# Two routed feed-forwards that gather rows by a list of tokens instead of scattering them into slots

## The chip, the cores and the metric

One core of one Trainium2 chip. The metric is the device time of one execution in microseconds (us). Engines: PE (TensorE, matmuls), PEld (its weight loads), DVE (VectorE), ACT (ScalarE), POOL (GpSimd) and SP (SyncE, which here only issues DMAs). All data are float32.

## The reference

A two-layer block over x of 64 batches x 32 tokens x 256 channels (2048 tokens in all). Each layer is x = x + cross(LN(x), ctx), x = x + self(LN(x)), x = x + ffn(LN(x)). The change touches the two feed-forwards:

```python
# layer 0: top-1 of 32 experts, hidden size 64, ReLU after both products
logits = x @ router_w.T + router_b
# layer 1: top-2 of 8 experts, hidden size 1024
probs = softmax(x @ gate_w.T); topw, sel = top_k(probs, 2); topw /= sum(topw)
gu = einsum('th,efh->etf', x, gate_up_w); gate, up = split(gu)
expert_out = einsum('etf,ehf->eth', up * gelu(gate), down_w)
out = einsum('eth,te->th', expert_out, combine)
```

Both are computed for chosen experts alone: the tokens are sorted by expert into tiles of 128 rows, each tile belonging to one expert. Tiles that are not full hold pads.

## The kernel before

The phases stand one after another, each in a block of its own: load; L0 cross and self attention over 4 passes of 512 tokens (`small_attentions`, names `L_`); L0 router and L0 experts (`routed_ffn0`, names `L0fr_`, `L0fe_`); L1 cross-attention over 257 context rows, 8 passes of 256 tokens with 8 batches each (`cross_attention`, `L1x_`); L1 self-attention (`L_` again); L1 router and L1 experts (`routed_ffn1`, `L1fr_`, `L1fe_`). Between two blocks all engines meet at a barrier (L63). Each engine has its own instruction list, written out by hand in order; semaphores tie them. A helper `step` on DVE makes each small operation wait for the last.

**L0 router.** DVE takes LayerNorm moments in three groups, ACT normalizes into XN (L1014), PE turns XN and makes logits (L892), DVE takes the maximum and a one-hot, PE counts ranks with a triangular and an all-ones matrix (L900, L901), DVE accumulates counts per expert (`counted`, L944). After the fourth pass DVE finds the first tile of each expert (L982 to L992) and the slot of every token (L994 to L999), then the expert of each tile (L1001 to L1005). SP has filled `x_slots0`, a DRAM array of 48 tiles x 128 rows, with zeros (L870) and loads all expert weights (L873). POOL scatters XN by slot with 16 indirect DMAs (L1044), one for each 128 tokens, and the block ends when they have landed.

**L0 experts.** 24 pairs of tiles. SP loads a pair (L1079); PE turns it (L1095), DVE copies it to SBUF (L1148) and copies the first weights of the next pair (L1141), PE makes hidden (L1110) and output (L1119), ACT applies ReLU (L1183, L1191), POOL scatters the 48 output tiles to token rows in DRAM (L1202), pads going to spare rows. Then SP loads the rows back (L1085) and DVE adds them to x in four operations (L1174). A split of the next phase's key weights in two parts (ACT L1193, DVE L1169) stands between.

**L1 cross-attention.** In a batch POOL subtracts the last context row (L1690), makes the low parts (L1683, L1674), DVE takes maxima and probabilities, PE scores, transposes and mixes. LayerNorm of the next pass is taken in the middle of a pass.

**L1 router.** As in L0, with top-2 and in two LayerNorm groups of 4 and 12 tiles. SP loads the weights of 7 of the 8 experts (3 MB each); the router's tables lie in the space of the eighth. During L1 self-attention SP filled `x_slots` (20.8 MB, L1750) with zeros and stored x to the output rows. POOL scatters each pass as soon as its slots are known, 32 indirect DMAs in all (L2030), of rows of 260 values: the 256 of x, two weights, an expert and the token's row.

**L1 experts.** 39 tiles, double buffered. SP reads the tile's place from a table and loads it (L2081), PE turns (L2094), gate and up (L2104), transposes hidden (L2114), down (L2127); POOL adds the result to the output rows with an accumulating indirect DMA (L2175).

Of the kernel before, what the change touches and what calls it, by code (L numbers as in the profile page):

```python
# [16 lines left out]
F32 = mybir.dt.float32  # L17
# [7 lines left out]
P = 128  # L25
# [199 lines left out]
def small_attentions(nc, tag, X, g, dram, over_heads, layers, x_rest=None, slots=None, tables_of_next=None, cross_weights=None):  # L225
# [13 lines left out]
    with ExitStack() as ctx:  # L239
# [43 lines left out]
        ZR = sb("zeros", [P, 4 * XE1]) if slots is not None else None  # L283
# [503 lines left out]
XE = D + 1  # L787


class RouterTables:  # L790


    def __init__(self, sem, region, dram):
# [3 lines left out]
        self.thresholds, self.pads = a.sb("thresholds", [P, TILES]), a.sb("pad_rows", [P, TILES0])  # L797
        self.tile_no = a.sb("tile_no", [1, TILES0])
        self.xn = a.sb("xn", [P, TILES, XE])
# [4 lines left out]
                      (self.thresholds[:, :], dram["thresholds"]), (self.pads[:, :], dram["pad_rows"]),  # L804
                      (self.tile_no[:, :], dram["tile_no0"]), (self.xn[:, :, D:XE], dram["row_no"].unsqueeze(2))]
# [7 lines left out]
def routed_ffn0(nc, tag, X, g, dram, nxt, pre):  # L813
# [5 lines left out]
    with ExitStack() as ctx:  # L819
        a = Scope(nc, ctx, tag)  # L820
        sb, ps, sem = a.sb, a.ps, a.sem
        xs = nc.dram_tensor("x_slots0", (TILES0 * P, XE), F32, kind="Internal").ap()
        ys = nc.dram_tensor("y_rows0", (1 + TOK + TILES0 * P, D), F32, kind="Internal").ap()
        XN = pre.xn
        W0 = sb("w_experts", [P, NE0, FW])
        POS = sb("slots", [P, TILES], U32)
        E32 = sb("tile_expert", [1, TILES0], U32)
        PAD = pre.pads
        HT = [sb(f"hidden_t{i}", [H0 + 1, 2, P]) for i in range(2)]
        s_zf, s_z, s_sc, s_one = sem("slots_zeroed"), sem("zeros"), sem("rows_scattered"), sem("ones_made")  # L830
        s_w0 = sem("experts_loaded")

        with ExitStack() as ctx2:
            a2 = Scope(nc, ctx2, tag + "r")
            RW, RB, IOTA, TRI, TH, TN = pre.router, pre.bias, pre.iota, pre.before, pre.thresholds, pre.tile_no
            ONE = a2.sb("ones", [P, P])
            ZR = a2.sb("zeros", [P, XE])
            XT = [a2.sb(f"xt{i}", [P, KT, CH]) for i in range(2)]
            LG = a2.sb("logits", [P, TPC, NE0])
            M8 = a2.sb("max8", [P, TPC, 8])  # L840
            I8 = a2.sb("idx8", [P, TPC, 8], U32)
            IF = a2.sb("idx", [P, TPC])
            OH = a2.sb("onehot", [P, TILES, NE0])
            CP = a2.sb("counted", [P, TILES + 1, NE0])
# [21 lines left out]
            with nc.Block() as block:  # L866
# [10 lines left out]
                def _(pe):  # L877
# [28 lines left out]
                    for c in range(PASSES):  # L906
                        logits(c)
                        if c + 1 < PASSES:
                            turn(c + 1)
                        if c > 0:  # L910
                            ranks(c - 1)
# [1429 lines left out]
```

## Time and profile before

| | us |
|---|---|
| median of 3 runs (1811.32 to 1815.54) | 1811.53 |
| the profiled execution | 1807.29 |
| its span, first to last instruction | 1805.2 |
| L0 router, until its last scatter has ended | 243.7 to 302.5 |
| L0 experts, from the first turn to the last addition to x | 309.1 to 390.1 |
| L1 cross-attention | 391.4 to 1115.6 |
| L1 self-attention | 1116.9 to 1249.2 |
| L1 router, until its last scatter has ended | 1250.7 to 1309.9 |
| L1 experts, from the first turn | 1321.9 to 1805 |

The span is the profile's own; the difference of 2.1 us to the execution's time lies around it. A timeline row gives start, duration, engine, line, operation, output and inputs, and in brackets how long the engine was idle before and what ended that.

### The profile page before, as it was taken

The page shows a single profiled execution, that of the slowest core. Times are in us where ns is not written, and L with a number is a line of the kernel's source. Part 1 is how long each engine was busy: PE and PEld are TensorE (multiplying, and loading weights), DVE is VectorE, ACT ScalarE, POOL GpSimd, SP SyncE. Part 2 cuts the span into 40 slices and gives each one's busy share as a digit, 9 for nine tenths or more (in the row PEclk, how much of TensorE's full clock was granted, in tenths as well). Part 3 has the DMA queues.
Part 4 walks back from the last instruction along what each step waited for, and adds up shares of the span by engine and source line. Part 5 has one row for each costly group of instructions (what it writes and reads, how often), then busy time and mean ns, then how long its engine had stood idle before and what let it go on. Part 6 is the DMA issues. An engine that isn't in the chain of part 4 may idle for free. (4 is left out here: it accounts for less than half of the span.)

```text
span 1805.2 us, 35953 instructions
## 1 busy us (share of the span) xinstructions
PE 1547.3 (86%) x12206; PEld 1139.4 (63%) x12207; DVE 940.4 (52%) x2564; ACT 753.5 (42%) x1668; POOL 601.3 (33%) x589
## 2 busy tenths in 40 slices
PE   5999761948999999999999997795469999999997
PEld 3655551837888878787878785464335665566554
DVE  2578753537575757676757573576412222222222
ACT  4664430436666666666666663552111111111111
POOL 3467513744333334342424241453601111111111
PEclk9999965969999999999999998896579999999999
DMA  7000056632222122121212121933941111111110
GB/s 228 27 3 2 2 146 226 196 117 73 60 59 59 58 58 63 53 67 50 73 44 73 44 74 32 386 116 124 400 173 24 21 23 21 23 21 23 20 23 12
DMA packets 118824, 148.91 MB, mean 82 GB/s; under 512 B 18754, under 2 KB 106946, under 8 KB 116674
## 3 DMA queue, kind: packets, MB, share of 16 engines
q1 hardware_dynamic: 108498, 129.74, 23.2%
q0 software_dynamic: 10224, 17.78, 4.3%
q8 instruction: 67, 1.10, 0.2%
q14 instruction: 35, 0.29, 0.1%
HBM read 99.88 MB, written 47.61 MB: 82 GB/s over the span
## 5 line engine op out<-in xcount | busy, mean ns | idle before, releaser
L1342 PE MATMUL L1x_pS<-L1x_ctx_t_parts,L1x_queries_to_context 128*128 128x258 f32 x1536 | 212.0, 288 | 13.2 <-DVE L1x_probs L1575 12.2
L1342 PEld LDWEIGHTS L1x_pS<-L1x_ctx_t_parts,L1x_queries_to_context 128*128 128x128 f32 x1536 | 197.2, 191 | 19.4 <-DVE L1x_probs L1575 8.5
L1342 PE MATMUL L1x_pM<-L1x_qt_parts,L1x_ctx_parts 128*128 128x512 f32 x768 | 196.5, 404 | 14.2 <-DVE L1x_qt_parts L1564 12.6
L1683 POOL TENSOR_TENSOR L1x_ctx_t_parts<-L1x_ctx_t,L1x_ctx_t_parts 128x514 fp32r<-128x514 f32 x64 | 76.6, 1197 | 388.4 <-ACT L1x_ctx_t_parts L1641 388.4
L2175 POOL DMA_INDIRECT out<-L1fe_y,L1fe_rows x39 | 60.6, 1555 | 428.0 <-DVE L1fe_y L2223 406.6
L2157 ACT ACTIVATE all_x<-L1fe_pG 128x512 f32<-128x512 f32 x78 | 46.6, 597 | 336.7 <-PE L1fe_pG L2104 336.7
L1342 PEld LDWEIGHTS L1x_pM<-L1x_qt_parts,L1x_ctx_parts 128*128 128x128 f32 x768 | 140.2, 188 | 54.5 <-DVE L1x_qt_parts L1564 17.6
L1654 ACT ACTIVATE L1x_pS<-L1x_pS,L1x_neg_max 128x257 f32<-128x257 f32 x256 | 114.8, 449 | 100.7 <-DVE L1x_neg_max L1557 94.5
L2127 PE MATMUL L1fe_pY<-L1f_w_experts,all_x 128*128 x624 | 144.9, 385 | 9.3 <-ACT all_x L2165 9.2
L2104 PE MATMUL L1fe_pG<-L1f_w_experts,all_x 128*128 x312 | 148.6, 599 | 1.2 <-DVE all_x L2185 1.2
L2104 PE MATMUL L1fe_pU<-L1f_w_experts,all_x 128*128 x312 | 149.4, 601 | 0.1
L2216 DVE COPY all_x<-L1fe_pH 128x512 f32<-128x512 f32 x39 | 27.0, 692 | 226.1 <-PE L1fe_pH L2114 226.1
L2127 PEld LDWEIGHTS L1fe_pY<-L1f_w_experts,all_x 128*128 128x128 f32 x624 | 115.3, 190 | 32.5 <-issue 18.4
L1564 DVE TENSOR_TENSOR L1x_qt_parts<-L1x_pA,L1x_qt_parts 128x512 fp32r<-128x512 f32 x128 | 87.1, 686 | 72.6 <-ACT L1x_qt_parts L1613 72.6
L1557 DVE TENSOR_REDUCE L1x_neg_max<-L1x_pS 128x1 f32<-128x257 f32 x256 | 106.1, 419 | 26.8 <-PE L1x_pS L1342 26.8
L1575 DVE TENSOR_SCALAR L1x_probs<-L1x_pS,L1x_recips 128x256 f32<-128x256 f32 x256 | 112.2, 480 | 5.3 <-DVE L1x_recips L1571 0.5
L2104 PEld LDWEIGHTS L1fe_pU<-L1f_w_experts,all_x 128*128 128x128 f32 x312 | 57.4, 191 | 80.3 <-issue 79.5
L1674 POOL TENSOR_TENSOR L1x_ctx_parts<-L1x_ctx,L1x_ctx_parts 128x512 fp32r<-128x512 f32 x64 | 81.7, 1277 | 51.6 <-ACT L1x_ctx_parts L1647 51.6
L2104 PEld LDWEIGHTS L1fe_pG<-L1f_w_experts,all_x 128*128 128x128 f32 x312 | 59.6, 192 | 60.5 <-issue 58.6
L725 POOL TENSOR_TENSOR L_s<-L_s,L_mx 128x512 f32<-128x512 f32 x48 | 53.1, 1123 | 118.6 <-DVE L_mx L587 118.2
L1515 DVE SCALAR_TENSOR_TENSOR L1x_queries_to_context<-L1x_pS,L1x_queries_to_context 128x256 fp32r<-128x256 f32 x160 | 57.1, 417 | 62.8 <-ACT L1x_queries_to_context L1599 61.9
L1690 POOL TENSOR_TENSOR L1x_ctx<-L1x_ctx,L1x_ctx_last_rows 128x512 f32<-128x512 f32 x64 | 82.5, 1289 | 0.0
(257 smaller groups left out, 2909.8 us busy)
## 6 DMA issues: line engine op xcount, KB each, us to landing
x_slots<-L_zeros SPq DMA_DIRECT2D x1, 20800.0 KB, 56.0
L1x_ctx_t<-in_ctxT SPq DMA_DIRECT2D x64, 257.0 KB, 2.7
L1x_ctx<-in_ctx SPq DMA_DIRECT2D x64, 256.0 KB, 2.7
L1f_w_experts<-in_ffn_gu SPq DMA_DIRECT2D x8, 2048.0 KB, 20.1
L1x_ctx_last_rows<-in_ctx_last SPq DMA_DIRECT2D x64, 128.0 KB
L1f_w_experts<-in_ffn_d SPq DMA_DIRECT2D x8, 1024.0 KB, 17.3
x_slots<-L0fr_zeros SPq DMA_DIRECT2D x1, 6168.0 KB, 27.6
L0fe_xs<-x_slots SPq DMA_DIRECT2D x24, 257.0 KB, 3.1
```

Of the source, the lines that this page charges most:

```text
L1342: mm = nc.tensor.matmul(out, lhs(x), rhs(y), start=(first and n == 0), stop=(last and n == len(PARTS) - 1))
L1515: ins = nc.vector.scalar_tensor_tensor(out=Gr[:, 1, m, :, h * L:(h + 1) * L], in0=src, scalar=XD ** -0.5, in1=Gr[:, 0, m, :, h * L:(h + 1) ...
L1557: nc.vector.tensor_reduce(NM[:, i, t:t + 1], pS[t][:, 0:SK], AX.X, ALU.max, negate=True).then_inc(s_nm, 1)
L1564: nc.vector.tensor_tensor(PTr[:, 1, k, :], pA[k][:, :], PTr[:, 0, k, :].bitcast(F32), ALU.subtract).then_inc(s_plo, 1)
L1575: nc.vector.tensor_scalar(PRv[:, i, t, :], pS[t][:, 0:KT * P], RC[:, i, t:t + 1], None, ALU.mult).then_inc(s_p, 1)
L1654: nc.scalar.activation(pS[t][:, 0:SK], pS[t][:, 0:SK], ACT.Exp, bias=NM[:, i, t:t + 1], accum_out=SM[:, i, t:t + 1]).then_inc(s_e, 1)
L1674: nc.gpsimd.tensor_tensor(CXr[:, i, 1], CX[:, i, :, :], CXr[:, i, 0].bitcast(F32), ALU.subtract).then_inc(s_cxl, 1)
L1683: nc.gpsimd.tensor_tensor(CTr[:, i, 1, :, 0:SK], CT[:, :, :], CTr[:, i, 0, :, 0:SK].bitcast(F32), ALU.subtract).then_inc(s_ctl, 1)
L1690: nc.gpsimd.tensor_tensor(CX[:, i, :, :], CX[:, i, :, :], CL[:, i, :].unsqueeze(1).to_broadcast([P, KT, D]), ALU.subtract).then_inc(s_cxd, 1)
L2104: mm = nc.tensor.matmul(bank[n][:, :], XST[:, i, k, :], W[:, bass.ds(e * WE + (k * 2 * F1 + off + n * 512), 512)], start=(k == 0), stop=(k ...
L2127: mm = nc.tensor.matmul(pY[:, :], HT[:, f, :], W[:, bass.ds(e * WE + (GU + f * D), D)], start=(f == 0), stop=(f == FT1 - 1))
L2175: pool.indirect_dma_start(out, bass.IndirectOffsetOnAxis(ap=ID[:, t:t + 1], axis=0), Y[:, t % 2, :], None, bounds_check=P + TOK - 1, oob_i ...
```

## The change

L0 and L1 alike: instead of a scatter into zeroed slots, the normalized rows are stored once, in order of tokens, in DRAM (`x_rows0`, `x_rows`, row 0 being zeros), and a list token_of_slot[128, tiles] says which row each slot takes. The rank of a token within its expert is split by DVE into a tile (HI) and a row (LO). POOL makes for each 128 tokens a matrix OHP[token, row] that holds the token's number at its row, DVE makes OHT[token, tile]; PE sums OHP.T x OHT over all tokens (16 matmuls in L0, 32 in L1). Slots that no token takes come out as 0, the zero row. DVE copies the list out of PSUM as integers, and POOL gathers each tile of 128 rows with an indirect DMA.

In L0 router and experts become one block. SP no longer loads pairs; POOL issues 48 gathers. SP stores the outputs by slot, in order (24 DMAs), instead of POOL's 48 scatters; the load of y and its four additions are gone, and cross-attention gathers y for 256 tokens at a time through the table of slots (16 gathers on POOL, 8 additions on DVE): the first ahead of its LayerNorm, one more in each batch of the first pass. The split of the key weights goes ahead of the first tile.

In L1 the fill of 20.8 MB becomes one row; the router's LayerNorm has three groups; four experts' weights are loaded in the router and four behind its first gathers; POOL issues 39 gathers, two in the router and later ones about two tiles ahead of use. Accumulating scatters stay.

```diff
-                    sp.wait_ge(s_z, 1)
-                    sp.dma_start(xs.rearrange("(t p) d -> p t d", p=P),
-                                 ZR[:, :].unsqueeze(1).to_broadcast([P, TILES0, XE])).then_inc(s_zf, 16)
...
+                sp.dma_start(xr[0:1, :], ZR[:, :]).then_inc(s_xd, 16)
+                rows = xr[1:1 + TOK, :].rearrange("(t p) d -> p t d", p=P)
+                for c in range(PASSES):
+                    sp.wait_ge(s_xn, c * TPC + TPC)
+                    sp.dma_start(rows[:, own(c), :], XN[:, own(c), :]).then_inc(s_xd, 16)
+                for u in range(N):
+                    sp.wait_ge(s_ye, u + 1)
+                    sp.dma_start(ys[2 * u * P:(2 * u + 2) * P, :].rearrange("(j p) d -> p j d", p=P), Y[u % YB][:, :, :]
+                                 ).then_inc(s_ys[u % YB], 16)
...
+                def token_list():
+
+                    for t in range(TILES):
+                        pe.wait_ge(s_oht, 1 if t < TILES - TPC else 2)
+                        pe.wait_ge(s_ohp, t + 1)
+                        mm = nc.tensor.matmul(pI[:, 0:TILES0], OHP[:, t, :], OHT[:, t, :], start=(t == 0),
+                                              stop=(t == TILES - 1))
+                    mm.then_inc(s_li, 1)
...
+                def own_rank(c):
+
+                    dve.wait_ge(s_rd, c + 1)
+                    step(nc.vector.tensor_tensor(SX[:, own(c), :], RK[:, own(c), :], OH[:, own(c), :], ALU.mult))
+                    step(nc.vector.tensor_reduce(RO[:, own(c)], SX[:, own(c), :], AX.X, ALU.add))
                     step(nc.vector.tensor_tensor(
+                        GH[:, own(c), :], RO[:, own(c)].unsqueeze(2).to_broadcast([P, TPC, TILES - 1]),
+                        TH[:, 1:TILES].unsqueeze(1).to_broadcast([P, TPC, TILES - 1]), ALU.is_ge))
+                    step(nc.vector.tensor_reduce(HI[:, own(c)], GH[:, own(c), :], AX.X, ALU.add))
+                    nc.vector.scalar_tensor_tensor(out=LO[:, own(c)], in0=HI[:, own(c)], scalar=-float(P),
+                                                   in1=RO[:, own(c)], op0=ALU.mult, op1=ALU.add).then_inc(s_lo, 1)
...
+                for c in range(PASSES):
+                    route(c)
+                    if c > 0:
+                        counted(c - 1)
+                        own_rank(c - 1)
+                counted(PASSES - 1)
...
+                step(nc.vector.tensor_tensor(TX[:, :, :], first.unsqueeze(1).to_broadcast([P, TILES, NE0]), OH[:, :, :],
+                                             ALU.mult))
+                step(nc.vector.tensor_reduce(T0[:, :], TX[:, :, :], AX.X, ALU.add))
+                tiles_onehot(0, TILES - TPC)
+                own_rank(PASSES - 1)
+                tiles_onehot(TILES - TPC, TILES)
+                step(nc.vector.tensor_tensor(
+                    GE[0:1, :, :], TN[0:1, :].unsqueeze(2).to_broadcast([1, TILES0, NE0 - 1]),
+                    TB[0:1, 5, 1:NE0].unsqueeze(1).to_broadcast([1, TILES0, NE0 - 1]), ALU.is_ge))
+                dve.wait_ge(s_li, 1)
+                nc.vector.tensor_copy(ID[:, :], pI[:, 0:TILES0]).then_inc(s_id, 1)
+                step(nc.vector.tensor_reduce(EF[:, :], GE[:, :, :], AX.X, ALU.add))
...
+                dve.wait_ge(nxt.wk_split, 1)
+                nc.vector.tensor_tensor(nxt.wk_parts[:, 1, :, :], nxt.wk, nxt.wk_parts[:, 0, :, :].bitcast(F32),
+                                        ALU.subtract).then_inc(nxt.wk_split, 1)
...
+                        nc.gpsimd.tensor_scalar(OHP[:, t, :], pre.rows[:, :], LO[:, t:t + 1], pre.row_no[:, t:t + 1],
+                                                ALU.is_equal, ALU.mult).then_inc(s_ohp, 1)
+                pool.wait_ge(s_xd, 16 * (PASSES + 1))
+                pool.wait_ge(s_id, 1)
+                for t in range(TILES0):
+                    u, j = t // 2, t % 2
+                    if j == 0 and u >= PB:
+                        pool.wait_ge(s_t, u - PB + 1)
+                    pool.indirect_dma_start(XS[u % PB][:, j, :], None, xr,
+                                            bass.IndirectOffsetOnAxis(ap=ID[:, t:t + 1], axis=0)
+                                            ).then_inc(s_xs[u % PB], 16)
```

In cross-attention (POOL's `gather_y(b + 1)` stands between the shift of a batch and the low part of the next), and in L1:

```diff
+                        if is_first(c) and b > 0:
+                            add_y(b)
                         if nxt is not None and b == AHEAD - 2:
+                            if is_first(c):
+                                dve.wait_ge(s_ya, nxt + 1)
                             layer_norm_moments(nc, dve, X, nxt, s, ln, XTP)
...
+                        if is_first(c) and b + 1 < XB:
+                            gather_y(b + 1)
...
+                def gather_y(n):
+
+                    wait(pool, s_ya, n - NY + 1)
+                    for t in range(XTP):
+                        pool.indirect_dma_start(YR[:, n % NY, t, :], None, w.y_slots,
+                                                bass.IndirectOffsetOnAxis(ap=w.slots[:, n * XTP + t:n * XTP + t + 1], axis=0)
+                                                ).then_inc(s_yr[n % NY], 16)
...
-                    for e in range(NE1 - 1):
+                    for e in range(EARLY):
                         load_expert(sp, e)
+                    rows = xr[1:1 + TOK, :].rearrange("(t p) d -> p t d", p=P)
+                    for c in range(PASSES):
+                        sp.wait_ge(s_xn, c * TPC + TPC)
+                        sp.wait_ge(s_wt, c + 1)
+                        sp.dma_start(rows[:, own(c), :], XP[:, own(c), :]).then_inc(s_xd, 16)
...
+                    pool.wait_ge(pre.zeroed, 32)
+                    pool.wait_ge(s_xd, 16 * PASSES)
+                    pool.wait_ge(s_id, 1)
+                    for t in range(2):
+                        gather(pool, t)
...
+                    sp.wait_ge(s_xs[1], 16)
+                    for e in range(EARLY, NE1):
+                        load_expert(sp, e)
...
+                    def next_rows(t):
+                        pool.wait_ge(s_t, t - 1)
+                        pool.wait_ge(s_ws, t - 1)
+                        gather(pool, t)
+
+                    for t in (2, 3):
+                        next_rows(t)
                     for t in range(NT_):
+                        if t + 4 < NT_:
+                            next_rows(t + 4)
                         pool.wait_ge(s_ye, t + 1)
```

## Rows read from the trace of the kernel before

**Rows 1.** The page: busy time per engine; TensorE clock in 40 slices, tenths.
```profile
PE 1547.3 (86%) x12206; PEld 1139.4 (63%) x12207; DVE 940.4 (52%) x2564; ACT 753.5 (42%) x1668; POOL 601.3 (33%) x589
...
PEclk9999965969999999999999998896579999999999
```

**Rows 2.** Windows: PE, PEld, DVE, ACT, POOL busy; clock; DMA share; GB/s.
```profile
1289.00:1309.90 20.90, 0.00 (x0) 0.00 (x0) 3.53 (x16) 0.00 (x0) 16.01 (x17) 0.50 1.04 404
```

**Rows 3.** Timeline, first router: start, us, engine, line, out<-in [idle before, releaser].
```profile
257.75 3.62 PE L892 MATMUL L0fr_pL<-L1w_mixed_context,L0fr_xt 128*128 128x32 f32 x16 [1.16 <-ACT L0fr_xt L1021]
...
266.30 0.29 DVE L926 TENSOR_TENSOR L0fr_logits<-L0fr_pL,L1w_mixed_context 128x128 f32<-128x128 f32 x1 [1.10 <-PE L0fr_pL L892]
...
270.34 0.29 DVE L926 TENSOR_TENSOR L0fr_logits<-L0fr_pL,L1w_mixed_context 128x128 f32<-128x128 f32 x1 [0.45 <-PE L0fr_pL L892]
...
275.36 0.66 DVE L982 TENSOR_TENSOR L0fr_more_than<-L0fr_counted,L1w_mixed_context 128x480 f32<-128x480 f32 x1
...
279.14 0.69 DVE L997 TENSOR_TENSOR L0fr_slot_masked<-L0fr_rank_of,L0fr_onehot 128x512 f32<-128x512 f32 x1
...
280.67 1.69 DVE L1001 TENSOR_TENSOR L0fr_tile_past<-L1w_mixed_context,L0fr_first_tile 1x1488 f32<-1x1488 f32 x1
281.66 1.76 POOL L1044 DMA_INDIRECT x_slots<-L1w_mixed_context,L0f_slots  x1 [25.81 <-DVE L0f_slots L999]
```

**Rows 4.** Line L1044, scatters of the first router: count, ns min/median/max; landing.
```profile
L1044 POOL DMA_INDIRECT x_slots<-L1w_mixed_context,L0f_slots x16: 965/969/1756, 281.7 to 301.6; - x16
...
DMA to landing us min/median/max: 2.4/2.7/6.0
```

**Rows 5.** Timeline, start of the first experts.
```profile
309.08 1.94 PE L1095 MATMUL L0fe_pX<-all_ident,L0fe_xs 128*128 128x128 f32 x8 [34.97 <-DMA L0fe_xs<-x_slots]
```

**Rows 6.** Timeline, end of the first experts, start of cross-attention.
```profile
365.94 0.60 PE L1095 MATMUL L0fe_pX<-all_ident,L0fe_xs 128*128 128x128 f32 x4
...
372.01 0.60 ACT L1191 ACTIVATE L0fe_y<-L0fe_pY 128x512 f32<-128x512 f32 x1 [0.68 <-PE L0fe_pY L1119]
...
374.43 2.29 DVE L1169 TENSOR_TENSOR L1w_wk_parts<-L1w_mixed_context,L1w_wk_parts 128x2048 fp32r<-128x2048 f32 x1 [6.89 <-ACT L1w_wk_parts L1193]
375.39 2.17 POOL L1202 DMA_INDIRECT y_rows<-L0fe_y,L0fe_rows  x1 [0.30 <-issue]
...
388.84 1.23 DVE L1174 TENSOR_TENSOR all_x<-all_x,L1w_mixed_context 128x1024 f32<-128x1024 f32 x1 [0.23 <-DMA L1w_mixed_context<-y_rows]
...
391.38 0.75 DVE L144 BATCH_NORM_STATS2 L1x_ln_stats<-all_x 128x6 f32<-128x256 f32 x2 [1.32 <-PEq L63]
```

**Rows 7.** Line L1202, scatters of the first experts.
```profile
L1202 POOL DMA_INDIRECT y_rows<-L0fe_y,L0fe_rows x48: 963/970/2170, 316.7 to 377.9; - x48
```

**Rows 8.** Line L2175, accumulating scatters of the second experts.
```profile
L2175 POOL DMA_INDIRECT out<-L1fe_y,L1fe_rows x39: 1550/1554/1607, 1347.5 to 1797.0; - x39
```

**Rows 9.** DMA issues: count, KB each, us from issue to landing.
```profile
x_slots<-L_zeros SPq DMA_DIRECT2D x1, 20800.0 KB, 56.0
...
L_L1a_bo<-in_L1a_bo SPq DMA_DIRECT2D x1, 128.0 KB, 4.0
```

**Rows 10.** Timeline, cross-attention, one batch.
```profile
445.12 1.20 POOL L1683 TENSOR_TENSOR L1x_ctx_t_parts<-L1x_ctx_t,L1x_ctx_t_parts 128x514 fp32r<-128x514 f32 x1 [2.33 <-ACT L1x_ctx_t_parts L1641]
...
450.27 3.04 PE L1342 MATMUL L1x_pM<-L1x_qt_parts,L1x_ctx_parts 128*128 128x512 f32 x12 [0.67 <-DVE L1x_qt_parts L1564]
```

**Rows 11.** Timeline, second router and the first tile behind it.
```profile
1282.95 0.19 DVE L1901 COPY L1f_w_experts<-L1fr_pL 128x32 f32<-128x32 f32 x1 [0.98 <-PE L1fr_pL L1856]
...
1287.92 0.35 DVE L1944 CAST L1f_slots<-L1f_w_experts 128x8 uint32<-128x8 f32 x1
...
1321.89 0.69 PE L2094 MATMUL L1fe_pX<-all_ident,all_x 128*128 128x128 f32 x2 [35.71 <-DMA all_x<-x_slots]
```

**Rows 12.** Line L2030, scatters of the second router; landing.
```profile
L2030 POOL DMA_INDIRECT x_slots<-all_x,L1f_slots x32: 956/960/1076, 1269.6 to 1308.9; - x32
...
DMA to landing us min/median/max: 5.6/6.3/6.8
```

More of the change, by code:

```diff
@@ L282, in small_attentions @@
         OT = sb("o_t", [P, KT, CH])
-        ZR = sb("zeros", [P, 4 * XE1]) if slots is not None else None
+        ZR = sb("zeros", [P, XE1]) if slots is not None else None
         ln = layer_norm_buffers(a)
@@ new lines, in routed_ffn0 @@
+        ONE = sb("ones", [P, P])
+        ZR = sb("zeros", [1, D])
+        XTR = [sb(f"xt_routed{i}", [P, KT, CH]) for i in range(2)]
+        LG = sb("logits", [P, TPC, NE0])
+        M8 = sb("max8", [P, TPC, 8])
+        I8 = sb("idx8", [P, TPC, 8], U32)
+        IF = sb("idx", [P, TPC])
+        OH = sb("onehot", [P, TILES, NE0])
+        CP = sb("counted", [P, TILES + 1, NE0])
+        RK = sb("rank_of", [P, TILES, NE0])
+        SX = sb("rank_masked", [P, TILES, NE0])
+        RO = sb("own_rank", [P, TILES])
@@ new lines, in routed_ffn0 @@
+        s_lo, s_ohp, s_oht, s_li = sem("rank_rows"), sem("row_onehots"), sem("tile_onehots"), sem("list")
+        s_id, s_e, s_pos = sem("tokens_known"), sem("experts_known"), sem("slots_known")
+        s_xs = [sem(f"rows_gathered{i}") for i in range(PB)]
+        s_wc = sem("first_weights_copied")
+        s_ys = [sem(f"y_stored{i}") for i in range(YB)]
+        s_t, s_te, s_h, s_hr = sem("x_transposed"), sem("xt_ready"), sem("hidden"), sem("hidden_ready")
+        s_y, s_ye = sem("y_projected"), sem("y_ready")
@@ L1865, in ranks, with token_list @@
                                          ).then_inc(s_rk, 1)
+                    def token_list():
+                        for i in range(TOP):
+                            pe.wait_ge(s_oht, i + 1)
+                            for t in range(TILES):
+                                pe.wait_ge(s_ohp, TOP * t + i + 1)
+                                mm = nc.tensor.matmul(pT[0][0][:, 0:SLOT_TILES], OHP[:, i, t, :], OHT[:, i, t, :],
+                                                      start=(i == 0 and t == 0), stop=(i == TOP - 1 and t == TILES - 1))
+                        mm.then_inc(s_li, 1)
                     pe.wait_ge(pre.loaded, pre.all_loaded)
@@ new lines, in _ @@
+                    for n in range(3):
+                        d = 1 << n
+                        nc.vector.tensor_copy(TB[:, n + 1, 0:d], TB[:, n, 0:d])
+                        step(nc.vector.tensor_tensor(TB[:, n + 1, d:NE1], TB[:, n, d:NE1], TB[:, n, 0:NE1 - d],
+                                                     ALU.add))
+                    first = TB[:, 3, :]
+                    for i in range(TOP):
+                        ins = nc.vector.tensor_tensor(TX[:, i], first.unsqueeze(1).to_broadcast([P, TILES, NE1]),
+                                                      OH[:, i], ALU.mult)
```

787 lines of the change are left out of this document (373 added, 414 removed).

## The prediction

> **What bounds the kernel now.** I read the page first: PE is busy for 1547 of 1805.2 us, and in the slices in which it is not, its clock digit falls to 5 or 6 [rows 1]. Those slices are the two routers and the ends beside them, so the change works where PE idles, and every microsecond taken off the chain there comes off the end: the phases are joined by barriers, and the reader can add them up. Then the windows: from 1289.0 to 1309.9 PE does nothing and POOL is the only engine that works (16.01 us), at the 1.2 GHz clock (0.50 in its row) [rows 2]. In the timeline of the first router the list of slots is ready at 280.7 and PE's first turn is at 309.08 [rows 3, 5]: between them stand 16 scatters at a pitch of 1.27 us (0.97 each and 0.30 between), their landing, a barrier and a load. Behind the experts stand the scatters' lag, the load back and four additions: last output at 372.61, cross-attention at 391.38 [rows 6].
>
> **The change, part 1: first router to the first gather.** DVE gains an own rank in each pass: two operations on 128x128 (0.29 as the 128x128 row, 0.32 with the gap) [rows 3], two on 128x60 and a small one (0.2 each; the smallest row is 0.19 [rows 11]): 1.2 us. Three of them stand in the pass loop, 3.6 us, where DVE had waited 1.10 us before the third pass and 0.45 before the fourth [rows 3]: about 1.9 exposed, with a shorter wait behind. From 275.36 to the list of slots 5.4 us stay, less the rank addition (0.69, as the other 512-column operation [rows 3]) and the cast of 0.2: 281.8. Then the tile one-hot of 12 tiles (576 columns, by the 480 columns at 0.66: 0.8, and a 0.2 addition), the fourth own rank 1.2, four more tiles 0.5, and the tile_past operation, 1.69 as before but now ahead of the list: 286.2. POOL's last four OHP run beside it. No row shows one; 128 columns are at least 0.2 (nothing costs less) and at most the 1.20 of 514 columns [rows 10]; scaled by columns 0.3, I take 0.4: 1.6 us. PE's matmuls are like the 16 of 3.62 us, 0.226 each at 1.2 GHz [rows 3]: 12 run early, 4 behind each OHP. Both are hidden by the 1.69. List copy 0.2, and POOL starts 0.9 later, as it did after the cast: first gather at 287.3. What a gather costs on POOL is in no row. Ends: 0.97 as the plain scatters [rows 4, 7] and 1.55 as the accumulating ones [rows 8]; I take 0.97, since both are plain copies of 128 rows of 1 KB. Second gather issued at 288.6, landed 2.7 us after its issue as the median scatter [rows 4]: PE turns at 291.3 instead of 309.08, 17.8 earlier. The zero fill of the slots goes too, worth nothing: POOL waited for the slots until 281.66, not for it.
>
> DVE meanwhile does tile experts (1.7), casts (0.7), the key subtraction (2.29) and the first weights (1.0), done at 292, beside PE's turn. The subtraction costs something else: in the trace the scatter that starts at 375.39 inside it took 2.17 us and not 0.97, until 0.84 behind its end; the first scatter of the router took 1.76 inside the 1.69 us operation [rows 6, 3]. So one gather is held for 1.2 us.
> The Trainium skill's SBUF — State Buffer, section "Who interferes with whom", says that GpSimd is shut out while VectorE holds the shared ports, with two SBUF inputs or in a 2-port mode that copies can enter. On the first the trace agrees (2.17); on copies it does not, see the rivals.
>
> **Part 2: first experts.** Before, PE took 23 pairs in 56.9 us, 2.47 each [rows 5, 6]. Now POOL issues 2 gathers for each, 2.54. Gather 48 is issued at 287.3 + 47 x 1.27 + 1.2 = 348.2 and landed at 350.9; PE turned that pair at 365.94. Its output came 6.7 later with a backlog, now 5.4: 356.3. The store lands 2.7 later, taken as the scatters [rows 4], 359.0, and a barrier takes 1.3 (390.07 to 391.38 before [rows 6]): 360.3. Two gathers of y, second issued 1.3 later, landed at 364.3, addition of 512 columns 0.65 (half of 1.23 [rows 6]): LayerNorm at 365.0 instead of 391.38, **26.4 us earlier**. The store of XN (2 MB) is queued behind 6 MB of weights on SP but has 20 us.
>
> **Part 3: first pass of cross-attention.** Seven additions of 0.65 on DVE and 14 gathers on POOL. POOL idled 2.33 just where they stand, and 0.85 later [rows 10], against 2.54: the low part comes 0.3 late and is used several us after. DVE is nearer to the path: in the batch with the LayerNorm moments (1.1 us of extra work) PE waited 0.67 us for DVE [rows 10]. By this ratio 0.65 costs 0.35: **2.5 us lost** (ends 0 and 4.6, all seven bare).
>
> **Part 4: second router.** The third LayerNorm group lets PE turn the second pass 0.9 earlier; I carry this to the last pass: 1282.05 instead of 1282.95 [rows 11]. The old cast is 5.0 later; the split of the rank adds 1.0 (the splits in earlier passes fit in DVE's wait of 0.98 a pass [rows 11]): rows known at 1288.1. DVE then needs 3.9 us to the first tile one-hot (128x624 is 0.86; the log-step sum, three small steps, replaces eight of 0.2), 1292.0. POOL's eight OHP end at 1291.3. PE's 32 matmuls, at 1.2 GHz, are 7.2 us [rows 3]: 1299.2; at 2.4 GHz 3.6 less. Copy and POOL's start 1.1, two gathers 2.3: 1302.6; barrier 1.4, PE turns at 1304.3 instead of 1321.89: **17.6 us earlier**. What went: 13 scatters behind the last slots (1308.9 last start), a landing under the weights' traffic of 6.3 [rows 12], and the load of the first tile. The four late experts are 12.6 MB; at 404 GB/s [rows 2] 31 us, and the fifth tile starts 47 us behind the first (39 additions in 449.5 us: 11.8 a tile [rows 8]): hidden. If it were not, each us late would show. Later gathers are issued two tiles, 23 us, ahead, and stand on POOL before the accumulating scatter, 1.3 us in a tile of 11.8: hidden.
>
> **Part 5: fills.** The fill of 20.8 MB took 56 us of all DMA engines [rows 9] in L1 self-attention, whose operands were in SBUF; the stores behind it waited for x, not for it. Nothing.
>
> **Sum.** -26.4 + 2.5 - 17.6 = -41.5. From the profiled execution's 1807.29: 1765.8. The median of the runs shown, 1811.53, lies 4.2 above that execution: 1770.0. I say **1770**.
>
> **The rivals.**
> - *A gather costs POOL what an accumulating scatter does*, 1.55 [rows 8]. For: like that one it does more than a fixed source and a computed row. Against: the plain scatter builds the same 128 descriptors. 48 gathers x 0.58 = 28 in part 2, and 1 in part 3: 1799. Chance 0.11.
> - *The lists cost more than I count*: DVE and POOL now work beside each other on SBUF in both routers, and each OHP can be held by a DVE operation or hold one, as 1.76 and 2.17 were. 40 operations at 0.25 each: 10 us, 1780. Chance 0.10.
> - *DVE's weight copies hold the gathers.* The mechanism of the 2.17 row for each of the 48 copies of 0.23 us: 11 us, 1781. Against: 48 scatters ran beside the same copies at a median of 0.970 [rows 7]. Chance 0.02. It is the skill's rule (same page and section) applied to copies.
> - *Slower*: the pads. Of the 6144 slots of the first experts 4096 are pads, and every gather reads row 0 for them, some 85 of its 128 rows. If reads of one DRAM row stand in line, the gather and not POOL sets the pace of the pairs. It decides from 1.27 + 41/48 = 2.1 us a gather; at 3.0 us it costs 83: 1853. Against: the bias row of 1 KB read for 128 partitions landed in 4.0 us, queued among others [rows 9]. Chance 0.03.
> - *The idle time moves*: the barrier behind the second router, or the late weights, hold the first tiles, and half of the 17.6 stays: 1779. Chance 0.05.
>
> **How the numbers follow.** Forecast 0.69 (its own range 1762 to 1778: part 3's ends, PE's clock in part 4, OHP's ends). With the cases at 1779 to 1781, and short of the 1799 one, 1760 to 1788 holds 0.8. About 0.3% (5.4 us) is what a measurement tells from no change; every case but the slower rival lies further below than that, and one part in a hundred is left to what I have not seen: faster 0.95, same 0.01, slower 0.04.
>
> **What would show it.** Right: POOL's gathers in the first experts at 0.97 and a 1.27 pitch from about 287; PE's first turn near 291; cross-attention's moments near 365; its first pass 2 to 3 us longer; in the second router 32 matmuls in about 7 us and a first turn some 17 us earlier relative to the phase's start; tiles at 11.8 us after. Wrong: a gather longer than 1.3, PE waiting for gathers in more than a few pairs, a batch of the first pass over 7.5 us, PE waiting for an expert's weights at tile 4 to 7.

## The result, and the profile after

| | before | after | forecast |
|---|---|---|---|
| median, us | 1813.0 (4 runs, 1811.3 to 1815.5) | 1788.8 (4 runs, 1787.5 to 1791.3) | 1770 |
| ratio to before | | 0.9876, 95% interval 0.9859 to 0.9893 | 0.977 |
| profiled execution, span | 1807.29, 1805.2 | 1789.11, 1787.2 | 1765.8 |

The kernel is 24 us faster by the medians and 18.2 by the two profiled executions. The forecast was 41.5, and the time lies just above my range. The phases are joined by barriers, so the loss can be placed; the moments of the cross-attention, for one, start at 391.38 before [rows 6] and at 385.42 after, and its last addition to x starts at 1115.14 before and 1112.53 after and takes 0.42.

| stage of the profiled executions, us | before | forecast | after |
|---|---|---|---|
| start to PE's first turn of the first experts | 309.08 | 291.3 | 299.89 |
| from there to the cross-attention's moments | 82.30 | 73.7 | 85.53 |
| moments to the end of the cross-attention's last addition | 724.18 | 726.7 | 727.53 |
| from there to POOL's first memset of the second router (L1 self-attention) | 135.17 | 135.2 | 131.32 |
| memset to PE's first turn of the second experts | 71.16 | 53.6 | 62.88 |
| first turn to the end | 483.31 | 483.3 | 480.05 |

The page of the changed kernel, its lines that answer to [rows 1]:

```profile
PE 1572.3 (88%) x12302; PEld 1163.8 (65%) x12303; DVE 946.7 (53%) x2563; ACT 752.6 (42%) x1668; POOL 649.2 (36%) x647
...
PEclk9999955989999999999999999797589999999999
```

PE is busy for 25 us more, 21 of them in the two lists; the low clock digits stand where they stood.

The timeline of the changed kernel's first router and the start of its experts (start, us, engine, line, out<-in, count, idle time before and what ended it), which answers to [rows 3, 5]:

```profile
270.12 3.62 PE L927 MATMUL L0f_bank<-L1w_mixed_context,L0f_xt_routed 128*128 128x32 f32 x16 [0.31 <-ACT L0f_xt_routed L1159]
273.79 0.29 DVE L1015 TENSOR_TENSOR L0f_logits<-L0f_bank,L1w_mixed_context 128x128 f32<-128x128 f32 x1 [1.41 <-PE L0f_bank L927]
279.87 0.70 DVE L1106 TENSOR_TENSOR L0f_more_than<-L0f_counted,L1w_mixed_context 128x480 f32<-128x480 f32 x1
285.45 7.06 PE L943 MATMUL L0f_bank<-L0f_tile_onehot,L0f_row_onehot 128*128 128x48 f32 x32 [7.85 <-DVE L0f_tile_onehot L1052]
286.71 4.82 POOL L1199 TENSOR_SCALAR L0f_row_onehot<-L1w_mixed_context,L0f_rank_row 128x128 f32<-128x128 f32 x4 [4.66 <-DVE L0f_rank_row L1046]
287.02 1.69 DVE L1124 TENSOR_TENSOR L0f_tile_past<-L1w_mixed_context,L0f_first_tile 1x1488 f32<-1x1488 f32 x1
292.61 0.21 DVE L1128 CAST L0f_token_of_slot<-L0f_bank 128x48 uint32<-128x48 f32 x1 [3.90 <-PE L0f_bank L943]
293.73 1.23 POOL L1207 DMA_INDIRECT L0f_xs<-x_rows,L0f_token_of_slot  x1 [2.19 <-DVE L0f_token_of_slot L1128]
294.83 2.28 DVE L1136 TENSOR_TENSOR L1w_wk_parts<-L1w_mixed_context,L1w_wk_parts 128x2048 fp32r<-128x2048 f32 x1
295.25 2.70 POOL L1207 DMA_INDIRECT L0f_xs<-x_rows,L0f_token_of_slot  x1 [0.30 <-issue]
299.89 1.09 PE L952 MATMUL L0f_bank<-all_ident,L0f_xs 128*128 128x128 f32 x4 [7.39 <-DMA L0f_xs<-x_rows,L0f_token_of_slot]
```

The list has 16 matmuls in the code and x32 in the trace: one float32 matmul is two instructions. POOL's row one-hots take 0.79 each (four in 3.11 to 3.21 in the earlier passes), and the last four 4.82, with the 1488-element comparison beside them. The list is known at 292.61, not at 286.4.

The gathers of the first experts by their line (count, ns min/median/max; then from issue to landing, us), and the timeline of the last pairs:

```profile
L1207 POOL DMA_INDIRECT L0f_xs<-x_rows,L0f_token_of_slot x48: 942/946/2698, 293.7 to 354.5; - x48
...
DMA to landing us min/median/max: 2.9/4.1/13.9
```

```profile
342.99 0.60 PE L952 MATMUL L0f_bank<-all_ident,L0f_xs 128*128 128x128 f32 x4
345.51 0.60 PE L952 MATMUL L0f_bank<-all_ident,L0f_xs 128*128 128x128 f32 x4
...
357.54 0.66 PE L952 MATMUL L0f_bank<-all_ident,L0f_xs 128*128 128x128 f32 x4 [1.43 <-DMA L0f_xs<-x_rows,L0f_token_of_slot]
361.09 0.66 PE L952 MATMUL L0f_bank<-all_ident,L0f_xs 128*128 128x128 f32 x4 [0.78 <-DMA L0f_xs<-x_rows,L0f_token_of_slot]
364.94 0.65 PE L952 MATMUL L0f_bank<-all_ident,L0f_xs 128*128 128x128 f32 x4 [0.77 <-DMA L0f_xs<-x_rows,L0f_token_of_slot]
368.50 0.66 PE L952 MATMUL L0f_bank<-all_ident,L0f_xs 128*128 128x128 f32 x4 [0.53 <-DMA L0f_xs<-x_rows,L0f_token_of_slot]
```

POOL issues at 0.946 and a pitch of 1.25, as forecast, and up to 345.51 the pairs turn 2.52 apart; PE is busy for 20.58 of the 21 us from 320 to 341, so its own work is as long as POOL's two issues. Then they turn 3.8 apart ((368.50 - 345.51) / 6) and PE waits for the transfers: the last gather is issued at 354.54, and its pair turns 14.0 us later.

The second router in the same view, which answers to [rows 11]:

```profile
1244.27 0.11 POOL L2102 MEMSET L1f_w_experts<- 128x16 f32 x1 [14.06 <-POOLq L63]
...
1276.72 13.61 POOL L2112 TENSOR_SCALAR L1f_w_experts<-L1s_rows,L1f_w_experts,L1s_row_no 128x128 f32<-128x128 f32 x16 [0.40 <-DVE L1f_w_experts L2012]
...
1287.09 13.88 PE L1922 MATMUL L1fr_pT<-L1f_w_experts 128*128 128x39 f32 x64 [6.87 <-DVE L1f_w_experts L2051]
...
1301.00 0.20 DVE L2061 CAST L1f_token_of_slot<-L1fr_pT 128x39 uint32<-128x39 f32 x1 [12.04 <-PE L1fr_pT L1922]
...
1307.15 0.66 PE L2170 MATMUL L1fe_pX<-all_ident,all_x 128*128 128x128 f32 x2 [6.18 <-PEq L63]
```

The 32 matmuls of this list are 64 instructions and 13.88 us, at a granted clock of 0.50 (1.2 GHz); POOL's one-hots were done at 1290.33 and PE worked on to 1300.97.

### The profile page after: what moved, and what is told of

Read it like the earlier page. It is cut to its first block and busy times, and to the rows that moved or that the text cites. A ratio compares the mean times of both kernels' runs of the same rounds, so it can differ in the third digit from the quotient of the medians.

```text
span 1787.2 us, 35858 instructions
## 1 busy us (share of the span) xinstructions
PE 1572.3 (88%) x12302; PEld 1163.8 (65%) x12303; DVE 946.7 (53%) x2563; ACT 752.6 (42%) x1668; POOL 649.2 (36%) x647
## 5 line engine op out<-in xcount | busy, mean ns | idle before, releaser
L1816 POOL DMA_INDIRECT all_x<-x_rows,L1f_token_of_slot x39 | 38.4, 985 | 273.2 <-DVE L1fe_slot_weight L2280 253.5
```

## The experiments

Eight kernels: the changed kernel with one edit each, or, where it says so, with several. Whole times spread by 3 to 12 us between the executions of one kernel, as much as most effects, so each is read from its own stage, in distances inside one execution.

**Pads spread over rows.**

```diff
-    nc.vector.tensor_copy(ID, pI[:, 0:TILES0])
+    PD = (pI == 0) * row_no        # scalar_tensor_tensor; row_no = own token row, t of 16
+    ID = PD + pI                   # tensor_tensor
```

> Edit: in the first feed-forward the pads of the list no longer all name row 0; a pad at row p of its tile names the token row of that partition, so that the 128 reads of a tile of pads go to 128 different rows (what a pad's row holds is used by nothing that leaves the kernel). One more small operation on DVE ahead of the first gather, an estimate of 0.2 us from the list copy's 0.21. Theory 1 (the pads read one and the same row of DRAM, and their transfers fall behind the issue): the gap between the last gather's issue (354.54 in the changed kernel) and the transposes of its pair (368.50) falls from 14.0 us to the 4 to 5 us that a gather's landing takes at its median of 4.1; the run comes out 8 to 10 us below the changed kernel's 1788.8, near 1779. Theory 2 (the stores of the y rows and the gathers share the DMA engines, whichever rows are read): the share of DMA stays at 0.96 to 0.99 from 340 to 370 and the time within 1 us of 1788.8.

Measured: 1778.96 (1775.62 to 1787.31), ratio 0.9845, interval 0.9813 to 0.9877. Its gathers by line, its timeline around the last pair, and the window of the late pairs (busy time of PE, PEld, DVE, ACT, POOL; clock; DMA share; GB/s):

```profile
L1213 POOL DMA_INDIRECT L0f_xs<-x_rows,L0f_token_of_slot x48: 942/947/2704, 290.8 to 351.8; - x48
...
DMA to landing us min/median/max: 2.7/3.1/4.5
```

```profile
351.79 0.95 POOL L1213 DMA_INDIRECT L0f_xs<-x_rows,L0f_token_of_slot  x1 [0.31 <-issue]
...
356.62 0.60 PE L953 MATMUL L0f_bank<-all_ident,L0f_xs 128*128 128x128 f32 x4
...
372.61 0.75 DVE L144 BATCH_NORM_STATS2 L1x_ln_stats<-all_x 128x6 f32<-128x256 f32 x2
```

```profile
338.00:358.00 20.00, 20.00 (x129) 16.20 (x128) 9.65 (x24) 9.71 (x24) 11.39 (x12) 1.00 0.67 193
```

POOL's instructions are the same, the slowest landing falls from 13.9 to 4.5, and the last pair turns 4.83 us after the last issue and not 14.0. PE turns all late pairs 2.52 apart again, and the share of DMA from 338 to 358 is 0.67, where it was 0.97 from 341 to 370 of the changed kernel. Theory 1 holds, 9.1 us; the stores are the same in both kernels, so they alone are not the cause. The 4.83 are not a landing: PE is busy in all of the 20 us, the last pair's row shows no wait, and a landing takes 3.1 at the median. With the pads spread the last pair waits for PE's own work on the pairs ahead of it.

**Pads alone.**

```diff
-    nc.vector.tensor_copy(ID, pI[:, 0:TILES0])
+    nc.vector.tensor_scalar(ID, pI[:, 0:TILES0], 0.0, None, ALU.mult)
```

> Edit: the first list is multiplied by zero, so all 48 gathers of the first feed-forward read row 0 128 times each; the tokens' rows are left out, the work and its order are the same. Theory 1 (reads of one row are served one behind the other, and a tile of pads alone costs 1.9 us: the last pairs of the changed kernel, all pads, turned 3.55 to 4.4 us apart, a mean of 3.8, where POOL issues a pair in 2.5): all 24 pairs turn 3.8 us apart, the last one 23 x 3.8 = 87 us behind the first in place of 68.6, and the time comes to some 1807. Rival (only the stores that run beside, or the end of the stage, slow the last pairs): the pairs turn 2.5 us apart until the last seven, 1789.

Measured, one run: 1815.11. The first pair turned at 300.95, the last at 392.86: 91.9 us. The mean of 4.0 a pair covers three stretches.

```profile
300.95 1.09 PE L952 MATMUL L0f_bank<-all_ident,L0f_xs 128*128 128x128 f32 x4 [8.23 <-DMA L0f_xs<-x_rows,L0f_token_of_slot]
...
311.53 0.66 PE L952 MATMUL L0f_bank<-all_ident,L0f_xs 128*128 128x128 f32 x4 [0.74 <-DMA L0f_xs<-x_rows,L0f_token_of_slot]
...
334.20 0.67 PE L952 MATMUL L0f_bank<-all_ident,L0f_xs 128*128 128x128 f32 x4 [1.41 <-DMA L0f_xs<-x_rows,L0f_token_of_slot]
...
349.76 0.60 ACT L1179 ACTIVATE L0f_y<-L0f_bank 128x512 f32<-128x512 f32 x1 [9.04 <-DMA y_slots<-L0f_y]
...
360.52 0.60 ACT L1179 ACTIVATE L0f_y<-L0f_bank 128x512 f32<-128x512 f32 x1 [9.66 <-DMA y_slots<-L0f_y]
...
372.72 0.60 PE L952 MATMUL L0f_bank<-all_ident,L0f_xs 128*128 128x128 f32 x4
...
392.86 0.60 PE L952 MATMUL L0f_bank<-all_ident,L0f_xs 128*128 128x128 f32 x4
```

In the first ten pairs PE waits for the gathers each time. They turn 3.53 apart ((311.53 - 300.95) / 3) until the first store of y is issued at 311.45, and 3.78 apart ((334.20 - 311.53) / 6) beside the stores. Then the stores stand in line: ACT waits up to 9.66 us for a store's end before it can write the next y, and the next six pairs take 38.5 us, in which PE never waits for a gather. The last eight pairs turn 2.52 apart, out of buffers that filled meanwhile. So the first ten pairs decide for theory 1, and the rival's 2.5 stands only where gathers had been stored up. That the whole came near the expected 87 us is in part luck.

128 reads of one row thus cost 1.8 us, 14 ns each, and 1.9 us with stores beside them. This gives the shape seen before: by the given inputs 33 of the 48 tiles hold tokens, with 2176 pads, 66 in a tile, an estimate of 0.9 us, below POOL's 1.25; the other 15 are pads alone, 1.9. From there the transfers fall behind: 15 x (1.9 - 1.25) = 9.8, against 9.1 measured. The time rose by 8 us more than forecast: 4.9 in the pairs (91.9 against 87), 1.1 ahead of the first turn (0.8 of it between the first gather's issue and the turn, 7.0 us in place of 6.2, since these gathers too now read one row) and 2.7 from the moments to the second router, which is not explained.

**Key subtraction behind the last pair.**

```diff
-    first list, tile experts, (key parts 1) = key - (key parts 0), first_weights(0), pairs
+    first list, tile experts, first_weights(0), pairs, (key parts 1) = key - (key parts 0)
```

> Edit: the subtraction that makes the second part of the key weights (2.28 us of DVE at 294.83, during which a gather took 2.70 us instead of 0.95) runs behind the last pair of the first feed-forward. Theory 1 (late pairs wait for transfers, not for POOL's issue): the third gather is issued 1.8 us earlier and the first pairs turn some 2 us earlier, but the last pair still waits for its transfer; the gain is between 0 and 2 us: 1 us, near 1787.8. Theory 2 (POOL's issue pace sets the end): the whole 1.8 us arrive at the end, and 2.3 us more for the first weight copy that stood behind it: 1785 to 1787.

Measured: 1787.29 (1784.22 to 1790.37), ratio 0.9874, interval 0.9857 to 0.989: no difference in the whole time. In its stage the last gather is issued 59.05 us behind the first, 1.76 less than before the edit, and the last pair turns 72.38 behind the first gather in place of 74.77 (75.83 and 76.13 in the next two kernels, which also keep the subtraction in place): 2.4 to 3.7. The part of it above 1.76 is not explained. That the transfers set the pace did not cost the gain; as I read it, an earlier start moves the whole line of transfers. The 1.76 is POOL's hold by one DVE operation with two operands in SBUF, as in [rows 6].

**The first list in float32r.**

```diff
-    OHP = sb("row_onehot", [P, TILES, P]);        OHT = sb("tile_onehot", [P, TILES, TILES0])
+    OHP = sb("row_onehot", [P, TILES, P], F32R);  OHT = sb("tile_onehot", [P, TILES, TILES0], F32R)
```

> Edit: the one-hots of the first feed-forward's list are float32r, so each of the 16 matmuls is one pass and not two (all its numbers, up to 2048, are exact in it). Theory 1 (a float32 matmul is two instructions of 0.22 us at 1.2 GHz, and this is what made the list 7.06 us where 3.6 was forecast): x16 in place of x32, 3.5 us busy; the last four wait for the last row one-hot of POOL, which ends at 291.53, so the list copy moves from 292.61 to about 292.0 and the time by 0.6 us, to 1788.2. Rival: a single pass at 48 columns costs as much as both passes did: x16 at 0.44 us, nothing moves.

Measured: 1785.79 (1785.49 to 1788.53), ratio 0.9875, interval 0.9859 to 0.9892. Its group of list matmuls (busy us, mean ns, idle time before and releasers):

```profile
L943 PE MATMUL L0f_bank<-L0f_tile_onehot,L0f_row_onehot 128*128 128x48 f32 x16 | 4.3, 386 | 10.2 <-DVE L0f_tile_onehot L1052 7.9 <-POOL L0f_row_onehot L1199 2.3
```

One instruction a matmul; the first twelve took 2.76 us, 0.23 each, where a float32 matmul takes 0.44, both at a granted clock of 0.50. PE now waits 2.3 us for POOL. From the first logits to the list's copy it takes 38.87 us; in the kernel with the key edit, whose float32 list ran at the same clock, 39.33. The gain is 0.46 of the 0.6 expected, since POOL ends the list.

**The same, with the row one-hots on DVE.**

```diff
-    pool: OHP[:, t] = (rows == LO[:, t]) * row_no[:, t]    behind each pass's ranks
+    dve:  OHP[:, t] = (rows == LO[:, t]) * row_no[:, t]    behind each pass's ranks
```

> Edit: as in the float32r list, and the row one-hots of the first feed-forward are made by DVE behind each pass's ranks in place of POOL (0.79 us each there). Theory 1 (list matmuls and POOL's one-hots each alone end the list at about 292; only both together free it): DVE takes an estimate of 0.2 us each from its 128x192 and 128x576 comparisons (0.37 and 0.76 us), so 0.8 us a pass, half of it in DVE's waits of 1.41 us for the logits; after the ranks of the last pass at 286.6 come 1.2 us of one-hots and the last matmuls; the list copy is at 289 to 290 in place of 292.6, the time 2.5 to 3.5 us below 1788.8, near 1786. Rival: DVE's longer passes give it all back (4 passes of 0.8 us): the copy stays at 292 and the time at 1788.8 or above.

Measured: 1790.85 (1787.82 to 1793.3), ratio 0.9895, interval 0.9876 to 0.9914.

```profile
L1050 DVE TENSOR_SCALAR L0f_row_onehot<-L1w_mixed_context,L0f_rank_row 128x128 fp32r<-128x128 f32 x16 | 4.5, 342 | 0.1
```

0.28 us of DVE each (4.5 / 16), 1.1 a pass. The counts are complete 29.59 us after the first logits, 26.55 in the float32r kernel; behind them the list takes 9.92 instead of 12.32. So 3.0 are lost and 2.4 won, and the list's copy stands at 39.51, 0.6 later. The rival was right: DVE's waits in the loop did not hide it.

**The second list in bfloat16.**

```diff
-    OHP[:, i, t] = (rows == LO) * row_no                     # POOL, float32, two steps
-    OHT[:, i]    = (tile_no == TL)                           # DVE, 2 operations on 624 columns
-    32 matmuls of OHP and OHT, 39 columns, float32; cast
+    OHP[:, i, t] = (rows == LO)                              # POOL, bfloat16, one step
+    OHT[:, i, t] = (tile_no == TL) * (128 t | p + 1)         # DVE, 32 operations on 78 columns, bfloat16
+    32 matmuls of OHP and OHT, 78 columns; the two halves added; cast
```

> Edit, in the second feed-forward only: the row one-hots are bfloat16 and hold ones alone (POOL's operation has one step, not two); each token number is laid out as two parts that bfloat16 holds exactly (128 t and p + 1) in 78 columns of the moving tile one-hots, made by DVE tile by tile; 32 matmuls of one pass in place of 32 of two; the two parts are added at the end. Theory 1 (the 64 instructions of the float32 list, 13.88 us from 1287.09, end it, and not POOL's one-hots, which end at 1290.33): the list is known when DVE has made its 32 pieces, an estimate of 0.17 us each from the small DVE operations of 0.16 to 0.22, so 5.4 us behind 1286.1 instead of 14.9 us: PE's first turn is 8 to 9.5 us earlier after the phase's start (54 in place of 62.9), the time 1780. If POOL's one-hots bind instead (rival), the gain stops at 1290.33 less the 1301.00 of the copy plus nothing for a faster POOL: also some 10 us at most; it is shown by PE's idle time ending on POOL's one-hots, not on DVE's. A POOL that takes 0.79 us for 128x128 with one step as well says that its price is not the second step.

Measured: 1782.37 (1781.35 to 1788.02), ratio 0.9851, interval 0.9828 to 0.9874. Its timeline:

```profile
1244.05 0.11 POOL L2115 MEMSET L1f_w_experts<- 128x16 f32 x1 [13.73 <-POOLq L64]
...
1282.98 5.04 POOL L2125 TENSOR_SCALAR L1f_w_experts<-L1s_rows,L1f_w_experts 128x128 bf16<-128x128 f32 x8 [1.62 <-DVE L1f_w_experts L2019]
...
1285.92 7.00 DVE L2062 SCALAR_TENSOR_TENSOR L1f_w_experts<-L1s_tile_no,L1f_w_experts 128x78 bf16<-128x78 f32 x32
...
1286.28 6.95 PE L1927 MATMUL L1fr_pT<-L1f_w_experts 128*128 128x78 bf16 x32 [6.01 <-DVE L1f_w_experts L2062]
...
1299.69 0.66 PE L2182 MATMUL L1fe_pX<-all_ident,all_x 128*128 128x128 f32 x2 [6.46 <-PEq L64]
```

From the memset to PE's first turn 55.64 us in place of 62.88: 7.24 earlier. PE follows DVE, whose 32 pieces take 0.22 each and not 0.17, which is what is short of the 8 to 9.5. The 64 instructions were the end of this list, and not POOL. POOL's one-step one-hots take 0.58 to 0.63 (eight in 4.67 and in 5.04), the two-step ones 0.79 to 0.85 (sixteen in 13.61). Step and type changed together here, and both together are worth 0.2 us: most of the price is neither.

**All four together.** The pads spread, the key subtraction late, the first list in float32r and the second in bfloat16, all as above.

> Edit: pads spread over rows, key subtraction behind the last pair, float32r list in the first feed-forward, and the bfloat16 list in the second, all in one. If the effects add (pads 9.2 us of the stage, key 1.8 to 2.4, float32r list 0.5, second list 8 to 9): 1788.8 - 9.2 - 1.8 - 0.5 - 8.5 = 1769, between 1766 and 1772; a ratio of 0.977 to before. Rival: with the pads spread, POOL's issue of 60.95 us sets the stage's end alone, so key_late brings its 1.8 in full, and nothing is lost by adding. Below 1765 or above 1774 the effects would not be additive.

Measured: 1770.49 (5 runs, 1768.52 to 1776.63), ratio 0.9781, interval 0.976 to 0.9802; the changed kernel's interval ends at 0.9859. This is faster than both kernels, and the effects add. The gap from the last issue (352.94) to the last pair's turn (358.21) is 5.3. Counted from the first gather, the last pair turns after 64.33 us, against 65.78 with the pads spread alone: 1.45 of the subtraction's 1.8 arrive, as PE's own work now sets the pace.

**The same, with the comparison for the tiles' experts behind the list.**

```diff
-    GE = (tile_no >= first_tile); wait for the list's matmuls; ID = PD + pI
+    wait for the list's matmuls; ID = PD + pI; GE = (tile_no >= first_tile)
```

> Edit: as in best, and the comparison for the experts of the tiles (1.69 us on one partition, 1488 elements) runs on DVE behind the list's copy and not ahead of it. Theory (a DVE operation on 1488 elements holds POOL: the last four row one-hots took 4.82 us with it beside them and 3.1 to 3.2 without): they take 3.1 us, the first list is known 1.6 us earlier; the comparison now runs beside the first gather and holds it for up to 0.7 us; so the last pair of the first experts turns 0.9 to 1.6 us earlier after the first logits than in best (358.21 less its first logits), and the time is 1 us below best, 1769.5. Rival (the last four are slow by themselves, since they wait for nothing else): 4.8 us again, and the list no earlier; the time is that of best or 0.5 us above.

Measured: 1772.38 (5 runs, 1767.12 to 1773.55), ratio 0.9773, interval 0.9754 to 0.9791: not told apart from the one before. Its timeline:

```profile
287.98 3.28 POOL L1206 TENSOR_SCALAR L0f_row_onehot<-L1w_mixed_context,L0f_rank_row 128x128 fp32r<-128x128 f32 x4 [4.67 <-DVE L0f_rank_row L1048]
...
292.20 1.69 DVE L1133 TENSOR_TENSOR L0f_tile_past<-L1w_mixed_context,L0f_first_tile 1x1488 f32<-1x1488 f32 x1
293.18 1.81 POOL L1214 DMA_INDIRECT L0f_xs<-x_rows,L0f_token_of_slot  x1 [1.91 <-DVE L0f_token_of_slot L1132]
```

The last four one-hots take 3.28 and not 4.82, and the first gather now takes 1.81 in place of 1.23. From the start of those four to the last pair's turn it is 69.74 us in place of 71.13: the 1.4 is there. Counted from the first logits, as I had written it, it is 104.58 in both: in this execution one more pass of logits ran at 1.2 GHz (3.62 us and not 1.97), and its last ranks came 1.4 later.
The Trainium skill's SBUF — State Buffer, section "Who interferes with whom", says that a VectorE operation with two SBUF inputs contends with GpSimd's reads. The trace agrees, also for an operation on one partition: 1.54 us of hold on the one-hots.

## Why the prediction was wrong

**Part 1, failed in the price of the list.** Two terms were mis-sized. "PE's matmuls are like the 16 of 3.62 us, 0.226 each": those 16 rows are 8 matmuls in the code (four tiles, two halves), so a float32 matmul is 0.45 us at 1.2 GHz, and the list 7.06 and not 3.6. A row one-hot on POOL, which I took at 0.4 between 0.2 and 1.20, is 0.79. And "both are hidden by the 1.69" was the wrong way round: the 1.69 us comparison holds the one-hots. From the counts' completion to the list's copy I had 9.1 us, and it took 12.7. The float32r kernel and the last one show that PE and POOL end this list at nearly the same time, so that mending one alone brought 0.46. The ranks in the pass loop were sized right: from the first logits to complete counts I had 26.1, and six of the experiments, whose ranks are the changed kernel's, show 26.6. In the profiled execution of the changed kernel itself it took 29.4, because all four passes of logits ran at 1.2 GHz (3.62 each); in the kernel before and in those six the last two ran at 2.4 GHz (1.97), and in the last experiment only the fourth (28.0). The code of these passes is the same in all, so I count the 2.8 us as the execution's and not the change's; what decides it was not tried.

**Part 2, failed in one step: "issued at 348.2 and landed at 350.9".** The issue was right (0.95 and 1.25 against 0.97 and 1.27; one gather held for 1.75 and not 1.2). The last pair turned 14.0 us after the last issue and not 2.7. 9.1 of the 11.3 are the pads, by the spread kernel. The other 2.1 are the term that let PE turn a pair as soon as it had landed: PE needs 2.52 for a pair, as long as the two issues, so in the spread kernel it comes to the last pair 4.8 us after the issue, busy to the end. Behind it, last turn to moments took 16.9 against 14.1 by my terms, 16.0 in the spread kernel: the last output ended 7.5 after the turn where I had 5.4, and the two gathers of y with their addition took 5.5 where I had 4.7. I had the mechanism among the rivals and priced it with a mean, "some 85 of its 128 rows", from which 2.1 us a gather was never reached. A mean over tiles hid that 15 of them are pads alone, and they come last, where nothing behind them makes up for it. At 0.03 it was far too low.

**Part 3, right in kind and too small.** 2.5 us lost in the first pass of cross-attention were forecast (the ratio named there, 0.67 of 1.1, gives 0.40 for 0.65 and not 0.35, so 2.8). The cross-attention took 724.18 before and 727.53 after, 3.4 more, and 3.0 to 6.0 more in the eight other kernels; only one trace of the kernel before stands against them. From POOL's first low part to its eleventh, which is the first pass and the start of the second, it is 117.74 and 121.12, the same 3.4. The batch with the moments in the changed kernel, which answers to the last of [rows 10], and the last addition to x before (1115.14) and after:

```profile
439.60 1.05 DVE L1598 TENSOR_TENSOR all_x<-all_x,L1x_heads_t 128x512 f32<-128x512 f32 x1
...
445.03 3.04 PE L1354 MATMUL L1x_pM<-L1x_qt_parts,L1x_ctx_parts 128*128 128x512 f32 x12 [1.63 <-DVE L1x_qt_parts L1580]
...
1115.14 0.42 DVE L1502 TENSOR_TENSOR all_x<-L1x_pM,all_x 128x256 f32<-128x256 f32 x1 [3.03 <-PE L1x_pM L1445]
...
1112.53 0.42 DVE L1514 TENSOR_TENSOR all_x<-L1x_pM,all_x 128x256 f32<-128x256 f32 x1 [3.03 <-PE L1x_pM L1457]
```

PE waits there for DVE five times, 5.7 us in all, where it waited three times, 1.9 us, before; 0.67 became 1.63. An addition of y that I took at 0.65 takes 1.05 there. These waits point to DVE and its additions; no experiment takes them or the gathers out.

**Part 4, failed in the same count.** Of the 9.3 us that lack, 6.7 are the matmuls (13.9 and not 7.2), 1.5 stand before them (POOL's and DVE's steps) and 1.1 behind them (2.8 from the last gather's end to the turn, where I had 1.7, 0.3 of it a slip: 1302.6 and the barrier's 1.4 are 1304.0). The bfloat16 kernel brought back 7.24 of them.

**Part 5, doubtful where it says "Nothing".** The L1 self-attention, in which the fill of 20.8 MB ran, got shorter: 133.75 us from its first moments to the second router before, 129.86 after, 129.4 to 130.0 in seven of the eight other kernels and 132.62 in the last. In the kernel before, PE stands still for 5.05 us in the middle of 128 matmuls while the fill has the DMA engines full (391 GB/s):

```profile
1174.39 1.94 PE L458 MATMUL L_psS<-L_k_of_heads,L_q_t 64*32 64x128 f32 x58 [5.05 <-issue]
```

It waits for nothing that the profile shows, and none of the nine kernels without the fill has such a wait above 1.9 us in this stage. That the fill held up PE is likely and was not tested. It hid the loss of part 3 in the whole: two errors of opposite sign.

Also not forecast are 3.3 us in the second experts: 1.1 because PE reached 2.4 GHz one group of matmuls earlier (the first pU group took 2.02 us and not 3.10), and 1.9 because every other tile came after 11.91 us and not 12.02. Whether the loads of the tiles, now on POOL in place of SP, did the latter was not tested.

In sum 23.3 us lie between the 41.5 of the forecast and the 18.2 of the profiled executions. 9.1 are the pads, 3.6 and 9.3 the two lists with the waits around them, 2.8 the clock of one execution, 2.1 PE's work behind the last gather, 2.8 the tail of the first experts, and 0.9 the cross-attention; against these stand 3.9 (L1 self-attention) and 3.3 (second experts) that no step of mine had forecast. They are luck: without them the time would have been near 1796. Two of my rivals came at once, "the lists cost more than I count" and the pads, where I had priced each alone: together their 10 and 9 are what carried the time past the range.

## What to carry to other kernels

Before a row's count is used as a number of matmuls, count them in the code: a float32 matmul is two instructions here. Price an irregular transfer by its worst stretch and its place, not by the mean: 128 reads of one row cost 1.8 to 1.9 us, hidden under an issue pace of 1.25 only while they are mixed. The same holds for reading an experiment: its mean of 4.0 us a pair was three stretches of 3.5 to 3.8, some 6.4 and 2.5. A stage that comes out as forecast can hide two errors, so cut it at every phase. Pads that name their own partition's row cost two operations of 0.2 us and gave 9 us; numbers that a narrow type holds exactly, in two parts where needed, halve a list's matmuls.

## What the runs showed of the hardware

- 128 gathered reads of 1 KB from one row of DRAM are served in 1.8 us, 14 ns each (1.9 us with stores beside them), and the stores wait too (ACT waited up to 9.7 us for a store's end); from 128 different rows they keep up with 1.25 us.
- A comparison of 128x128 on POOL with a pointer operand takes 0.79 us with two steps in float32, 0.58 to 0.63 with one step in bfloat16; the same with two steps on DVE takes 0.28.
- The float32r matmul of 48 columns took 0.23 us at 1.2 GHz (granted clock 0.50), the float32 one 0.44 in two instructions; the bfloat16 ones of 78 columns were never the bound (0.22 a piece, DVE's pace).
- A DVE subtraction with two operands in SBUF (2.28 us) held the issue of a gather on POOL: 2.70 us in place of 0.95, and 0.96 once it was moved away. The weight copies on DVE (0.23 us) did not hold the gathers (median 0.946).
